# One head's copy of four PSUM banks moves from ScalarE and VectorE to VectorE alone, in every second row tile of a graph-attention stage

**Trace summary.** The page is one execution under the profiler, slowest core; times in us unless marked ns, Lnnn a source line. Parts: engine busy times, 40 slices in busy tenths (PEclk is TensorE's granted clock), DMA queues, the critical chain, the costliest instruction groups (busy, mean ns, idle before and its releaser), DMA issues.

```text
span 732.2 us, 17980 instructions
## 1 busy us (share of the span) xinstructions
PE 687.2 (94%) x7160; PEld 605.7 (83%) x7160; DVE 564.9 (77%) x949; ACT 440.1 (60%) x570; POOL 175.0 (24%) x184
## 2 busy tenths in 40 slices
PE   8999999999999967999999999999999999999995
PEld 7878888888888866887888788888886699999994
DVE  4868887888888779999999999999986834333335
ACT  4733434434334489999999999999994312111212
POOL 1600010010000046444444454445420000000000
PEclk9999999999999998999999999999999999999999
DMA  6106353453443323787777777777789099999973
GB/s 216 73 1 230 137 206 118 151 192 115 164 179 115 144 115 137 294 318 296 315 299 311 305 312 299 311 309 296 288 316 426 17 411 426 424 427 428 428 320 116
DMA packets 30665, 182.76 MB, mean 250 GB/s; under 512 B 3600, under 2 KB 9104, under 8 KB 9104
## 3 DMA queue, kind: packets, MB, share of 16 engines
q1 hardware_dynamic: 30608, 181.95, 63.1%
HBM read 100.15 MB, written 81.79 MB: 248 GB/s over the span
## 4 chain that ended last, share of the span: by engine, by line
PE 43%; issue 24%; ACT 16%; DVE 15%; POOL 1%; DMA 1%; DVEq 0%; POOLq 0%; ACTq 0%
PE banks L968 12%; PE banks L941 11%; PE banks L1063 7%; ACT eb L711 7%; DVE att L1479 5%; PE banks L950 4%; ACT eb_more L711 3%; DVE eb L1470 3%; PE banks L1076 2%; ACT att L719 2%; ACT eb L706 2%; DVE eb_more L1470 1%; PE banks L1135 1%; PE banks L927 1%; PE banks L982 1%
## 5 line engine op out<-in xcount | busy, mean ns | idle before, releaser
L1076 PE MATMUL banks<-att,xw 128*64 128x128 f32 x2048 | 125.7, 276 | 0.0
L1076 PEld LDWEIGHTS banks<-att,xw 128*64 128x64 f32 x2048 | 110.5, 137 | 10.4 <-issue 9.7
L1479 DVE COPY att<-banks 128x1536 f32<-128x1536 f32 (+1 forms) x64 | 109.7, 1714 | 4.6 <-PE banks L1063 4.6
L1063 PE MATMUL banks<-ident,eb 128*128 128x128 f32 x704 | 93.7, 284 | 20.3 <-ACT eb L711 17.7
L1190 PE MATMUL banks<-ring,emb 128*64 128x128 f32 x1920 | 108.5, 273 | 0.0
L1063 PEld LDWEIGHTS banks<-ident,eb 128*128 128x128 f32 x704 | 78.1, 144 | 35.2 <-ACT eb L711 22.3
L1190 PEld LDWEIGHTS banks<-ring,emb 128*64 128x64 f32 x1920 | 104.6, 137 | 1.8
L1470 DVE CUSTOM_DVE_ANT_0 eb<-eb,adjt 128x2048 f32<-128x2048 f32 x43 | 104.3, 2427 | 0.3 <-POOL eb L535 0.3
L968 PE MATMUL banks<-vhl,att_hl 128*128 128x512 f32 (+1 forms) x512 | 101.9, 346 | 0.6 <-ACT att_hl L638 0.6
L638 ACT ACTIVATE att_hl<-banks 128x512 fp32r<-128x512 f32 x64 | 38.3, 600 | 97.2 <-PE banks L950 95.9
L941 PE MATMUL banks<-khl,qcur 128*128 128x512 f32 x384 | 95.2, 397 | 1.6 <-DVE qhl L1276 1.6
(11 more groups left out here) (161 smaller groups left out, 938.7 us busy)
## 6 DMA issues: line engine op xcount, KB each, us to landing
att_dram<-att SPq DMA_DIRECT2D x60, 1024.0 KB, 5.0
ring<-att_dram SPq DMA_DIRECT2D x30, 2048.0 KB, 17.9
adjt<-in_adj SPq DMA_DIRECT2D x16, 1024.0 KB, 6.7
adjm_dram<-msk SPq DMA_DIRECT2D x16, 1024.0 KB, 4.8
adjt<-adjm_dram SPq DMA_DIRECT2D x16, 1024.0 KB, 7.0
x_sb<-in_x SPq DMA_DIRECT2D x4, 512.0 KB, 5.5
out<-ob SPq DMA_DIRECT2D x8, 256.0 KB, 2.4
wqkv<-in_wqT SPq DMA_DIRECT2D x1, 256.0 KB, 4.0
```

The lines of the kernel that those rows point to most:

```text
L1063: last = pe.transpose(bank[n][:, t * P:(t + 1) * P], slot(m, h)[:, j * P:(j + 1) * P], ident[:])
L1076: last = pe.matmul(bank[4 + KC * b + c][m * E:(m + 1) * E, 0:P], xw[:, j, h * E:(h + 1) * E], att[:, h, j * P:(j + 1) * P], start=(j == 0) ...
L1479: dve.tensor_copy(att[:, h, first * CH:].rearrange("p (b n) -> p b n", b=NCH - first), banks0123[:, first:]).then_inc(attB, 1)
```

**Starting point.**

- median of 3 runs: 735.25 us (734.87 to 736.01)
- profiled execution: 734.01 us, span 732.2 us
- TensorE, VectorE, ScalarE, GpSimd busy over the span: 94%, 77%, 60%, 24%
- 400 to 540 us (graph stage): TensorE, VectorE, ScalarE, GpSimd busy: 128.80, 139.16, 140.00, 66.57 of 140 us
- VectorE's copy of the last head of the last tile but one: ends at 538.83 us
- TensorE's transposes of the next head: start at 538.87 us, and enter bank 1 after four of sixteen, in a run of 1.97 us

**Task.**

```python
h = relu(layernorm(x))
x = x + L0(h)                                  # dense attention
X = relu(layernorm(x))
Xw = einsum("hnd,hde->hne", heads(X), W)       # 4 heads, N = 2048
sig = sigmoid(f1[:, :, None] + f2[:, None, :])
att = masked_softmax(adj * sig, adj != 0)      # 4 x 2048 x 2048
Xc = merge(einsum("hij,hjd->hid", att, Xw))
emb = mlp_block(batchnorm(Xc))
Y = merge(einsum("hij,hjd->hid", att, heads(emb)) @ W.T)   # the same att again
x = x + mlp_block(elu(Y))
```

**Patch.** In the steps u = 1, 9, ..., 57 (head 1 of the tiles 0, 2, ..., 14) VectorE copies all four banks and ScalarE none. These are the tiles in which VectorE has no batch-norm statistics at h = 2, where it makes the copy of head 1. In the step behind each of them, the transposes wait for VectorE's copy before bank 0 rather than before bank 1. The counts of attA follow, and the loop that issues the transfers is written out, since its counts are no longer regular.

```diff
+        def all_dve(u):
+            return u < H * (T - 1) and u % (2 * H) == 1
+
+        def act_copies(u):
+            return u - (u + 2 * H - 2) // (2 * H)
...
-            def store_att(u, h):
+            def store_att(u, h, copies):
                 sp.wait_ge(attB, u + 1)
-                sp.wait_ge(attA, u + 1)
+                sp.wait_ge(attA, copies)
...
-            spill(0, 0, first=True)
-            with sp.Fori(1, T - 1, 2) as i:
-                spill(i, 1)
-                spill(i + 1, 0)
-
-            spill(T - 1, 1, last=True)
+            for i in range(T):
+                spill(i)
...
# ScalarE
-                        copy_eT(i, h - 1)
+                        if not all_dve(H * i + h - 1):
+                            copy_eT(i, h - 1)
                         exp(i, m, h)
...
# TensorE, transpose_e
-                    if n == 0:
-                        wait(pe, attA, u)
-                    elif n == (2 if u > H * (T - 1) else 1):
+                    first = 2 if u > H * (T - 1) else 0 if u > 0 and all_dve(u - 1) else 1
+                    if n == 0 and first > 0:
+                        wait(pe, attA, act_copies(u))
+                    if n == first:
                         wait(pe, attB, u)
...
# VectorE, copy_eT
-                first = 2 if i == T - 1 else 1
+                first = 2 if i == T - 1 else 0 if all_dve(H * i + h) else 1
                 dve.tensor_copy(att[:, h, first * CH:].rearrange("p (b n) -> p b n", b=NCH - first),
                                 banks0123[:, first:]).then_inc(attB, 1)
```

More of the change, by code:

```diff
@@ L408, in load_adjm, with spill @@
                 sp.dma_start(adjt[:, b], adjm_dram[tile_cols(i), :]).then_inc(adjm_in[b], 16)
-            def store_att(u, h):
+            def store_att(u, h, copies):
                 sp.wait_ge(attB, u + 1)
-                sp.wait_ge(attA, u + 1)
+                sp.wait_ge(attA, copies)
                 sp.dma_start(att_dram[bass.ds(tile_no(u, T * H), 1)].rearrange("o p n -> p (o n)"),
                              att[:, h]).then_inc(att_out[h], 16)
-            def spill(i, b, first=False, last=False):
+            def spill(i):
                 for h in range(H):
[L418 to L423, removed]
-            spill(0, 0, first=True)
-            with sp.Fori(1, T - 1, 2) as i:
-                spill(i, 1)
-                spill(i + 1, 0)
-            spill(T - 1, 1, last=True)
+                    u = H * i + h
+                    if h == 0 and i < T - 1:
+                        load_adjm(i + 1, (i + 1) % 2)
+                    if u > 0 and (h == 0 or i < T - 1):
+                        store_att(u - 1, (h - 1) % H, act_copies(u))
+            for i in range(T):
+                spill(i)
             def load_ring(b, tile, c):
@@ L1069, in attend_pair @@
                     u = H * i + 2 * c + 2
-                    pe.wait_ge(attA, u)
+                    pe.wait_ge(attA, act_copies(u))
                     pe.wait_ge(attB, u)
@@ L1121, in _ @@
             pe.wait_ge(wmlp_in, 32)
-            pe.wait_ge(attA, H * T)
+            pe.wait_ge(attA, act_copies(H * T))
             pe.wait_ge(attB, H * T)
```

**Effect.** Run time stayed within half a per cent, up by 0.3%.

The kernel with the change took 737.14 us (median of 20 runs, 734.71 to 740.33), the kernel before 734.87 us (median of 20 runs, 734.27 to 738.86): ratio 1.003, 95% interval 1.0019 to 1.0041. It is slower by 0.3%, 0.06 us inside the upper end of the range that was predicted, and outside the band of 0.2% that was called likeliest.

The account below looks back on a forecast made before the run. The prediction took ScalarE and VectorE as level in the graph stage, VectorE pacing it after the change. VectorE ending 0.9 us later, less 0.5 us of slack, gave about +0.4 us: no measurable change, 735.6 us, range 734.3 to 737.2 us.

Parts of the forecast that it names:

- the band of 0.2% that was called likeliest: Whole kernel: time within 0.2% of the kernel before, chance 0.62; faster by over 0.2% had 0.12, slower 0.26.
- the two engines were level: Graph stage, per pair of tiles: ScalarE's chain takes 34.9 us and VectorE 34.78 us, level within 0.1 us.
- most of the fourth bank is free: VectorE's copy: fourth bank costs 0.54 us, of which 0.43 fills the wait for GpSimd's sigmoid; a pair grows 0.11 us.
- ScalarE can't use its 0.48 us: ScalarE, per pair: the spared 0.48 us copy gains nothing, since its next copy needs transposes waiting for VectorE's longer copy.
- About +0.4 us for the whole stage: Graph stage: VectorE ends 0.9 us later over eight pairs, 0.5 us of it slack before bank 1: about +0.4 us.
- all eight pairs of tiles at the same 0.11 us: VectorE in the graph stage: each pair grows by 0.54 - 0.43 = 0.11 us, to 34.89 us, over eight pairs.
- The strongest way to a slower end: TensorE's later transposes make VectorE wait some 0.3 us more a pair, 2.4 us over eight, to 738.0 us; slower: 0.26.

**Why the kernel became slower where no change was predicted.**

**The main cause.** The first of the eight moved copies, in step 1 (head 1 of the first row tile), falls into TensorE's start-up of the stage. The transposes of step 2 now wait for the whole of the longer copy, and start about 8 us after the exponential of step 1 instead of 6.5 us. In two of the three profiles with this copy and nothing added, TensorE then did them at a lowered clock, in 3.0 to 3.1 us; in the third it did them in 1.94 us. VectorE waits for the slow ones, and since it paces the stage from then on, it never wins that back. In two executions of the same program the stage, from the exponential of step 1 to the last tile's copy of `rb`, took 277.14 us with a granted clock of 0.57 in the stretch of these transposes and 276.14 us with 1.00; before the change it took 275.67 us. The time of the whole kernel goes the same way. With the moved copies alone it was 736.94 us beside 734.70 us; with step 1 left out of them 735.51 us; and with all of them, but TensorE kept at 2.4 GHz by 80 extra transposes, 735.20 us beside 734.86 us. Those extra transposes make the old kernel no faster (735.35 us).

**That the time fell into the predicted range**, which ended at 737.2 us, was luck. The measured 737.14 us is 0.06 us inside it; the sum that was forecast came to +0.4 us, the measured change is +2.27 us, and nothing in the sum stood for the start of the stage.

**That the two engines were level** was right. The prediction put ScalarE at 34.9 us for a pair of tiles and VectorE at 34.78. After the change VectorE takes 34.90 us, and 34.89 were predicted.

**That most of the fourth bank is free** was right. The longer copy fills the time in which VectorE had been held by GpSimd: the maximum behind the copy, 2.70 us before, takes 2.28 us now, and starts 0.03 us before the sigmoid ends. The page "SBUF — State Buffer" of the Trainium skill, section "SBUF: two separate sides", says that GpSimd and a VectorE instruction with two inputs in SBUF share a pair of ports, which the one that starts first holds for its whole instruction. The trace agrees in the main: the maximum, which reads two tiles, was 0.42 us longer where 0.56 us of the sigmoid were still to run.

**That ScalarE can't use its 0.48 us** was right, and for the reason given: its next copy waits for transposes that now wait, ahead of bank 0, for VectorE. ScalarE lost 0.46 us there.

**About +0.4 us for the whole stage** was the right sum for a TensorE at full clock, but in part by luck. In the execution of the change whose transposes of step 2 ran at 2.4 GHz, the stage took 276.14 us against 275.67, +0.47 us. The prediction had VectorE 0.9 us later, less a slack of 0.5 us before bank 1 in the last tile. In that execution TensorE starts the transposes behind the last moved copy 1.5 us later against the start of the stage, and then goes on without a gap; two idle spells of 0.50 us that it had before absorb 1.0 us of it. Both terms were too small by 0.5 to 0.6 us, and the errors cancel.

**The step that failed** is the one that took all eight pairs of tiles at the same 0.11 us. All its rows came from the middle and the end of the stage, with TensorE at 2.4 GHz and busy. The first pair is different: TensorE had been idle for 4.69 us before the first transposes and for 2.8 to 3.1 us before the next. The profiled start of the stage shows a granted clock between 0.50 and 1.00, not the same in two executions of one program. Where it is low, as in the first profiled execution of the change, the first pair costs VectorE 0.95 us (19.62 instead of 18.67 us from the exponential of step 1 to the copy of step 4), not 0.11, and the stage grows by 1.47 us, not 0.4. Where it is high at step 2, the first pair costs nothing by the same two marks (18.66 us). The old kernel can take a low clock: with only the issue loop written out, its transposes of step 2 lasted 3.67 us in the profiled execution, and the stage 275.81 us, since they started 1.5 us earlier than after the change.

**The strongest way to a slower end** named in the prediction, TensorE pushing back VectorE by 0.3 us in every pair, did not occur: in the middle of the stage VectorE's copies waited for no transposes, and a pair took 34.90 us throughout. VectorE did wait for transposes in the first pair, 1.10 and 0.26 us where the clock was low. That this rival's 2.4 us lie close to the 2.27 us measured is chance.

**What stays open.** The stage explains 0.5 us at full clock and 1.5 to 1.6 us at the lower one, of a median loss of 2.2 to 2.3 us. Where the other 0.7 to 0.8 us come from was not shown. They went too when TensorE was kept busy, but each of these ratios has an interval of 0.1 to 0.2% to either side, some 1 us. Executions that start late are one candidate. In two of the seven new profiles, of the change and of the moved copies alone, the first loads landed late and the whole program ran 4.1 to 4.2 us late by the start of the stage; a second profile of the very same program started on time, so the program does not fix it. The kernel before has long executions too (up to 738.86 us). Whether the change makes them more frequent was not settled. That the written-out issue loop would be the reason was tried, and nothing speaks for it: alone it took 734.94 us beside 734.70 us, and the moved copies with the old loop started late as well.

**What to carry to other kernels.**

Work moved from one engine to another that is as full gains nothing if the receiver then sets the pace; compare the two engines' time for one period, start to start, before counting what the giver saves. A price read in the steady part of a loop holds for the steady part: look at its first period by itself, above all where TensorE comes out of an idle spell, and where a moved wait makes that spell longer. A stage's length between two marks in the trace tells such a change better than the time of the whole, which here scattered by 5.6 us.

**What the runs showed of the hardware that was not expected.**

TensorE's clock at the start of a stage is not a property of the program. The same program had a granted clock of 0.57 in one execution and 1.00 in another in the stretch after the same idle spell of 2.5 us. The page "TensorE: Matmul & The Clock Gate" of the Trainium skill, section "Part 1: The HAM clock gate", says that the same kernel may run a different number of its first products at the lower clock from run to run; the two profiles agree, with 3.13 and 1.94 us for the same sixteen transposes.

Eighty transposes of a constant, in time in which TensorE had been idle, held the clock at 1.00 through that start (274 to 300 us) in the profiles of both kernels that had them. By themselves they gained nothing (735.35 us beside 734.86 us). What they did was to take away the cost of the moved copies at step 1, whose transposes fell from 3.57 to 1.97 us, and at step 2, from 3.00 to 1.94 us.
